# GpSimd's bias add, the column order of the 32x32 blocks and the order of two DMA reads in a post-norm linear-attention and gated-FFN layer

## The diff under test

Five things are changed together.

- GpSimd adds the bias once `den` of the turn is formed, beside VectorE's reciprocal, and no longer after the last `h_lo`.
- A block transpose now reads 32 neighbouring columns for each j (`j s`) where it read columns four apart (`s j`). The channel rows that result are in another order, so the rows of the proj, gate and up weights are loaded in that order.
- Batches 0, 1 and the last, which are transposed on TensorE, are written with turned columns by `att_of(turned=True)` and `normed_turned`; x1 in plain order is normalized once more, by a further `normed`, for batch 0 and for the last batch.
- In SyncE's program the write and read of att stand ahead of the copy of x1.
- The load of x for batch i+2 stands behind them.

```diff
--- before.py
+++ after.py
@@ -133,7 +133,7 @@
         proj_mm, r1_ok = signals("proj_mm", 2), signals("r1_ok", 2)
         st1_ok, mv1_ok, ve1_ok, rstd1_ok, x1_ok = (signal(f"{n}_ok") for n in ("st1", "mv1", "ve1", "rstd1", "x1"))
         x1T_mm, x1T_hi_ok, x1T_lo_ok = signals("x1T_mm", KC), signals("x1T_hi_ok", KC), signals("x1T_lo_ok", KC)
-        x1_copied = signal("x1_copied")
+        x1_copied, x1_first_ok, x1_last_ok = signal("x1_copied"), signal("x1_first_ok"), signal("x1_last_ok")
         x1_sq_ok, x1_away, x1T_in = signals("x1_sq_ok", KC), signals("x1_away", KC), signals("x1T_in", KC)
         att_sq_ok, att_away, attT_in = signals("att_sq_ok", KC), signals("att_away", KC), signals("attT_in", KC)
         gate_mm, up_mm = signals("gate_mm", NH), signals("up_mm", NH)
@@ -167,6 +167,10 @@
         @block.sync
         def _(sp):
+            def rows_turned(w):
+
+                return w.rearrange("(j s) k n -> s j (k n)", j=NG)
+
             def load_xT(b):
                 sp.wait_ge(xT_lo_ok, b)
                 sp.dma_start(xT_raw[:], xT[b]).then_inc(xT_in, 16)
@@ -195,14 +199,14 @@
                 if any_i or i >= 2:
                     sp.wait_ge(out_ok, i - 1)
                     sp.dma_start(out[i - 2], out_sb[:].rearrange("p t c -> p (t c)")).then_inc(stored, 16)
+                if any_i or 0 < i < NB - 1:
+                    write_blocks(i, att_sq, att_sq_ok, att_way, att_away)
+                    read_turned(i, att_way, att_away, attT_raw, attT_in)
+                    sp.wait_ge(r2_ok[1], i)
+                    sp.dma_start(x1[:], r1[:]).then_inc(x1_copied, 16)
                 if any_i or i + 2 < NB:
                     sp.wait_ge(xb_ok, i + 2)
                     sp.dma_start(x_raw[:], x[i + 2]).then_inc(x_in, 16)
-                if any_i or 0 < i < NB - 1:
-                    write_blocks(i, att_sq, att_sq_ok, att_way, att_away)
-                    sp.wait_ge(r2_ok[1], i)
-                    sp.dma_start(x1[:], r1[:]).then_inc(x1_copied, 16)
-                    read_turned(i, att_way, att_away, attT_raw, attT_in)
             sp.dma_start(xT_raw[:, 0, :], xT[0][:, 0, :]).then_inc(xT_half_in[0], 16)
             sp.dma_start(wq_raw[:], q_w).then_inc(wq_in, 16)
@@ -211,10 +215,10 @@
             sp.dma_start(consts[:], shape_consts).then_inc(consts_in, 16)
             sp.dma_start(x_raw[:], x[0]).then_inc(x_in, 16)
             sp.dma_start(bias_sb[:], bias.partition_broadcast(P)).then_inc(bias_in, 16)
-            sp.dma_start(wp_raw[:], proj_w).then_inc(wp_in, 16)
+            sp.dma_start(wp_raw[:], rows_turned(proj_w)).then_inc(wp_in, 16)
             load_xT(1)
-            sp.dma_start(wg_raw[:], gate_w).then_inc(wg_in, 16)
-            sp.dma_start(wu_raw[:], up_w).then_inc(wu_in, 16)
+            sp.dma_start(wg_raw[:], rows_turned(gate_w)).then_inc(wg_in, 16)
+            sp.dma_start(wu_raw[:], rows_turned(up_w)).then_inc(wu_in, 16)
             sp.dma_start(wd_raw[:], down_w).then_inc(wd_in, 16)
             sp.wait_ge(xb_ok, 1)
             sp.dma_start(x_raw[:], x[1]).then_inc(x_in, 16)
@@ -262,11 +266,11 @@
             xb_of(1)
             rstd_1(1)
             with pool.Fori(2, NB - 1) as i:
-                pool.wait_ge(h_lo_ok[NH - 1], i - 1)
+                pool.wait_ge(den_ok, i + 1)
                 xb_of(i)
                 rstd_2(i - 2)
                 rstd_1(i)
-            pool.wait_ge(h_lo_ok[NH - 1], NB - 2)
+            pool.wait_ge(den_ok, NB)
             xb_of(NB - 1)
             rstd_2(NB - 3)
             for n in range(2):
@@ -435,7 +439,7 @@
                 nc.vector.tensor_tensor(vk[:, :, P:NW], vkv[:, :, HP:HP + 1].to_broadcast([P, KC, HH]),
                                                    hcol.unsqueeze(1).to_broadcast([P, KC, HH]), ALU.mult).then_inc(vk_ok, 1)
-            def att_of(b):
+            def att_of(b, turned=False):
                 dve.wait_ge(num_mm, b + 1)
                 nc.vector.tensor_scalar(
@@ -443,6 +447,17 @@
                 dve.wait_ge(den_ok, b + 1)
                 nc.vector.reciprocal(rden[:], den[:]).then_inc(rden_ok, 1)
                 dve.wait_ge(rden_ok, b + 1)
+                if turned:
+
+                    for t in range(NT):
+                        for k in range(KC):
+                            last = nc.vector.tensor_tensor(
+                                att[:, t, k * P:(k + 1) * P].rearrange("p (u e j) -> p j u e", j=NG, e=HD),
+                                num_ps[:, t, k, 0:P].rearrange("p (j u e) -> p j u e", j=NG, e=HD),
+                                rden[:, t, k * HH:(k + 1) * HH].rearrange("p (j u) -> p j u", j=NG)
+                                .unsqueeze(3).to_broadcast([P, NG, HH // NG, HD]), ALU.mult)
+                    last.then_inc(att_ok, 1)
+                    return
                 for t in range(NT):
                     last = nc.vector.tensor_tensor(
                         att[:, t, :].rearrange("p (k n e) -> p k n e", k=KC, e=HD),
@@ -509,6 +524,14 @@
                 for t in tiles:
                     last = nc.vector.tensor_scalar(dst[:, t, :], r[:, t, :], mv[:, t, 0:1], rs[:, t:t + 1],
                                                    ALU.subtract, ALU.mult)
+                last.then_inc(ok, 1)
+
+            def normed_turned(dst, r, mv, rs, ok, tiles=range(NT)):
+
+                for t in tiles:
+                    last = nc.vector.tensor_scalar(dst[:, t, :].rearrange("p (k s j) -> p k j s", k=KC, j=NG),
+                                                   r[:, t, :].rearrange("p (k j s) -> p k j s", k=KC, j=NG),
+                                                   mv[:, t, 0:1], rs[:, t:t + 1], ALU.subtract, ALU.mult)
                 last.then_inc(ok, 1)
             def x1_of(b, dst):
@@ -550,7 +573,7 @@
             dve.wait_ge(wu_in, 16)
             rounded(wu_hi[:], wu_raw[:], w_hi_ok, 2)
             minus_hi(wu_lo[:], wu_raw[:], wu_hi[:]).then_inc(ffn_lo_ok[1], 1)
-            att_of(0)
+            att_of(0, turned=True)
             attT_lo_of(0)
             dve.wait_ge(wd_in, 16)
             rounded(wd_hi[:], wd_raw[:], w_hi_ok, 3)
@@ -560,16 +583,16 @@
             aggregated(st1, mv1, mv1_ok)
             variance(0, mv1, mv1_ok, ve1, ve1_ok)
             vk_of(1, A)
-            x1_of(0, x1)
+            dve.wait_ge(rstd1_ok, 1)
+            normed_turned(r2, r1, mv1, rstd1, x1_ok)
             dve.wait_ge(flag_mm, 1)
             nc.vector.reduce_sum(lo_flag[:], up_ps[0][0:1, 0:3], AX.X).then_inc(flag_ok, 1)
             x1T_lo_of(0, (gate_ps[1][:], up_ps[1][:]))
             def blocks_turned(sq, r, oks):
-
                 for k in range(KC):
                     nc.vector.transpose(sq[:, k, :].rearrange("p (j t s) -> p t j s", j=NG, t=NT),
-                                        r[:, :, k * P:(k + 1) * P].rearrange("p t (s j) -> p t j s", j=NG)).then_inc(oks[k], 1)
+                                        r[:, :, k * P:(k + 1) * P].rearrange("p t (j s) -> p t j s", j=NG)).then_inc(oks[k], 1)
             def x1_blocks(b):
                 dve.wait_ge(x1_ok, b + 1)
@@ -636,8 +659,10 @@
                 stats(st2, r2, 0)
                 stats(st2, r2, 1, st2_ok)
-            att_of(1)
+            att_of(1, turned=True)
             xT_lo_of(2)
+            normed(x1, r1, mv1, rstd1, x1_first_ok)
+            dve.wait_ge(x1_first_ok, 1)
             for i in (1, 2):
                 ffn_half(i)
                 attention_half(i)
@@ -656,9 +681,10 @@
             r1_of(i, pairs=True)
             for n in range(2):
                 dve.wait_ge(rstd1_pair[n], 1)
-                normed(x1_last, r1, mv1, rstd1, x1_pair[n], range(2 * n, 2 * n + 2))
+                normed_turned(att, r1, mv1, rstd1, x1_pair[n], range(2 * n, 2 * n + 2))
             r2_add(i - 1, 0, x1)
             x1T_lo_of(i, (A, B))
+            normed(x1_last, r1, mv1, rstd1, x1_last_ok)
             dve.wait_ge(r2_ok[0], i)
             stats(st2, r2, 0)
             r2_add(i - 1, 1, x1)
@@ -675,6 +701,7 @@
                 if j >= 1 and j + 1 < NH:
                     h_of(i - 1, j + 1)
                 h_lo_of(i - 1, j)
+            dve.wait_ge(x1_last_ok, 1)
             for t in range(NT):
                 dve.wait_ge(down_tile, t + 1)
                 nc.vector.scalar_tensor_tensor(
@@ -891,7 +918,7 @@
             num_of(1)
             pe.wait_ge(squares_ok[2], 1)
             mm(up_ps[0][0:1, 0:3], ones_col[:], lo_squares[:], start=True, stop=True).then_inc(flag_mm, 1)
-            x1T_of(0, x1, (gate_ps[1][:], up_ps[1][:]))
+            x1T_of(0, r2, (gate_ps[1][:], up_ps[1][:]))
             pe.wait_ge(flag_ok, 1)
             pe.reg_load(flag, lo_flag[:].bitcast(INT32))
             ffn_half(1)
@@ -910,7 +937,7 @@
                 for k in range(KC):
                     for t in (2 * n, 2 * n + 1):
                         last = nc.tensor.transpose((A, B)[k][:, t * P:(t + 1) * P],
```

(2 more changed lines are left out.)

## The program it belongs to

```python
def _layernorm(x, axis=-1, eps=1e-05):
    m = jnp.mean(x, axis=axis, keepdims=True)
    v = jnp.var(x, axis=axis, keepdims=True)
    return (x - m) / jnp.sqrt(v + eps)

def _L0_attn_ref(x, qkv_weight, proj_weight, proj_bias):   # x (16, 512, 256), H = 32, D = 8
    qkv = jax.nn.relu(jnp.einsum('bnc,oc->bno', x, qkv_weight)).reshape(B, N, 3, H, D)
    q, k, v = (qkv[:, :, 0], qkv[:, :, 1], qkv[:, :, 2])
    v_pad = jnp.concatenate([v, jnp.ones((B, N, H, 1), dtype=v.dtype)], axis=-1)
    vk = jnp.einsum('bnhe,bnhd->bhed', v_pad, k)
    vk_q = jnp.einsum('bhed,bnhd->bnhe', vk, q)
    proj_input = (vk_q[..., :D] / (vk_q[..., D:] + 1e-15)).reshape(B, N, C)
    return jnp.einsum('bnc,oc->bno', proj_input, proj_weight) + proj_bias

def _L0_ffn_ref(x, w_gate, w_up, w_down):                  # int32 weights / 127, HIDDEN = 768
    gate = jnp.einsum('bsd,hd->bsh', x, wg)
    up = jnp.einsum('bsd,hd->bsh', x, wu)
    h = jax.nn.silu(gate) * up
    return jnp.einsum('bsh,dh->bsd', h, wd)

x = _layernorm(x + _L0_attn_ref(x, qkv_weight, proj_weight, proj_bias), axis=-1)
x = _layernorm(x + _L0_ffn_ref(x, w_gate, w_up, w_down), axis=-1)
```

## Baseline

| | before |
|---|---|
| median of 3 runs | 555.2 us (555.19 to 559.64) |
| profiled execution: its time, its span | 555.09 us, 552.9 us |
| PE busy | 512.8 us (93%) |
| PE weight loads busy | 437.9 us (79%) |
| DVE (VectorE) busy | 480.2 us (87%) |
| ACT (ScalarE) busy | 224.3 us (41%) |
| POOL (GpSimd) busy | 73.0 us (13%) |
| mean granted TensorE clock | 0.997 |

### Its profile

How to read it: one execution, slowest core, us unless ns; L and a number is a source line. 1 busy time by engine, 2 the same in 40 slices (tenths; PEclk the granted TensorE clock), 3 DMA queues, 4 the chain that set the end, 5 groups by cost and what they waited for, 6 DMA issues and landing times.

```text
span 552.9 us, 9055 instructions
## 1 busy us (share of the span) xinstructions
PE 512.8 (93%) x3307; PEld 437.9 (79%) x3307; DVE 480.2 (87%) x991; ACT 224.3 (41%) x376; POOL 73.0 (13%) x57
## 2 busy tenths in 40 slices
PE   8879999898998989899898998989899898999895
PEld 5667888887887888788887888888788887888774
DVE  5788788989899898988989899898988989898886
ACT  3355425253442525425253442525425253432441
POOL 2020200102020010200102020010200102020011
PEclk9999999999999999999999999999999999999998
DMA  8411250534415244260434415144360434314111
GB/s 292 165 39 40 78 185 24 172 114 152 152 59 188 57 152 152 100 204 22 168 114 152 152 60 193 51 152 152 108 196 29 167 108 152 114 61 151 56 39 39
DMA packets 48302, 65.75 MB, mean 119 GB/s; under 512 B 2976, under 2 KB 32416, under 8 KB 48288
## 3 DMA queue, kind: packets, MB, share of 16 engines
q1 hardware_dynamic: 48288, 65.56, 35.9%
HBM read 35.14 MB, written 23.07 MB: 105 GB/s over the span
## 4 chain that ended last, share of the span: by engine, by line
DVE 42%; issue 42%; POOL 6%; PE 5%; DMA 2%; ACT 1%; SPq 0%; DVEq 0%; POOLq 0%
POOL rstd L241 5%; DVE out_sb L510 5%; DVE wg_raw L571 5%; DVE r L510 4%; DVE wu_raw L571 3%; DVE att L447 3%; DVE h_lo L407 3%; DVE x1T_lo L407 3%; DVE st L470 3%; DVE r L505 3%; DVE h L414 2%; DVE xT_lo L407 2%; PE up_ps L703 2%; DVE rden L444 2%; PE gate_ps L703 2%
## 5 line engine op out<-in xcount | busy, mean ns | idle before, releaser
L290 ACT ACTIVATE silu<-gate_ps 128x512 f32<-128x512 f32 x96 | 56.0, 588 | 114.3 <-PE gate_ps L703 114.3
L414 DVE SCALAR_TENSOR_TENSOR h<-up_ps,silu 128x512 f32<-128x512 f32 x96 | 66.1, 689 | 31.1 <-ACT silu L290 30.6
L285 ACT ACTIVATE h_hi<-h 128x512 fp32r<-128x512 f32 x96 | 60.7, 632 | 65.3 <-DVE h L414 65.3
L241 POOL TENSOR_TENSOR rstd<-ve,minus_half 128x4 f32<-128x4 f32 (+2 forms) x36 | 34.4, 954 | 399.0 <-DVE ve L482 399.0
L703 PE MATMUL gate_ps<-x1T_hi,wg_hi 128*128 128x512 f32 x192 | 75.6, 394 | 1.9 <-DVE x1T_lo L407 1.9
L703 PE MATMUL up_ps<-x1T_hi,wu_hi 128*128 128x512 f32 x192 | 75.8, 395 | 0.0
L703 PE MATMUL up_ps<-x1T_lo,wu_hi 128*128 128x512 f32 x192 | 75.3, 392 | 0.0
L703 PE MATMUL gate_ps<-x1T_lo,wg_hi 128*128 128x512 f32 x192 | 75.2, 392 | 0.0
L407 DVE TENSOR_TENSOR h_lo<-h,h_hi 128x512 fp32r<-128x512 f32 x96 | 64.0, 679 | 0.2
L282 ACT ACTIVATE kv<-abcd_ps 128x512 f32<-128x512 f32 x60 | 35.9, 601 | 58.0 <-PE abcd_ps L703 58.0
L741 PE MATMUL abcd_ps<-vk,qT 128*128 128x144 f32 x240 | 33.3, 292 | 24.2 <-DVE vk L435 22.3
(11 more groups left out here) (133 smaller groups left out, 1105.9 us busy)
## 6 DMA issues: line engine op xcount, KB each, us to landing
x_raw<-x_tok SPq DMA_DIRECT2D x16, 512.0 KB, 4.0
xT_raw<-x_chan SPq DMA_DIRECT2D x15, 512.0 KB, 4.4
out<-out_sb SPq DMA_DIRECT2D x15, 512.0 KB, 2.9
x_way<-wu_raw SPq DMA_DIRECT2D x28, 256.0 KB, 2.0
wd_raw<-x_way SPq DMA_DIRECT2D x28, 256.0 KB, 3.0
att_way<-wg_raw SPq DMA_DIRECT2D x28, 256.0 KB, 2.0
x<-r SPq DMA_DIRECT2D x14, 512.0 KB, 3.4
wkv_raw<-att_way SPq DMA_DIRECT2D x28, 256.0 KB, 4.0
```

Of the source, the lines that this page charges most:

```text
L241: nc.gpsimd.tensor_tensor(rs[:, tiles], ve[:, tiles], minus_half[:, tiles], ALU.pow).then_inc(rs_ok, 1)
L285: nc.scalar.activation(dst, src, ACT.Copy).then_inc(ok, 1)
L290: nc.scalar.activation(silu[:, j % 2, :], gate_ps[j % 2][:], ACT.Silu, scale=WSCALE).then_inc(silu_ok[j], 1)
L414: nc.vector.scalar_tensor_tensor(out=h[:, j, :], in0=up_ps[j % 2][:], scalar=WSCALE, in1=silu[:, j % 2, :], op0=ALU.mult, op1=ALU.mult).th ...
```

## Expected

The prediction took TensorE to bound the loop, idling only 1.72 us for vk. A loop gain of 20 to 22.4 us less 1 to 3 for the ends gave 533.5 to 538 us; it took 534, range 528 to 541.

## On the chip

The kernel now needs 4.3% less time.

The changed kernel takes 532.68 us (median of 4 runs, 531.51 to 535.58). The kernel before has a fourth run beside it now (559.33 us), and its median is 557.27 us (555.19 to 559.64). The ratio of the two is 0.9565, with a 95% interval of 0.9501 to 0.963: the change is 4.4% faster.

A forecast was written before the change was run, and what follows sets the result against it.

The forecast's parts named there:

- Step 1: At out_sb, ahead of vk: GpSimd's 2.40 us bias add stalls VectorE, so out_sb takes 3.52 us against 1.38.
- Step 2: Bias add moved beside VectorE's reciprocal stalls nothing; otherwise about 565 us (slower by over 1%: 0.04).
- Step 3: With block transposes as long as before, x1T_hi's DMA wait limits the gain to about 1.5 us a turn, 20 in all.
- Step 4: If neighbouring columns shorten the block transposes, a turn gains TensorE's whole 1.72 us wait for vk, at most 22.4 us in all.
- Step 5: At both ends, second norms of x1, about 1.4 us each, and perhaps slower turned-column writes: 1 to 3 us for both.
- Step 6: In SyncE's DMA order, the att reads and the x load have slack, with transposes shortened or not; no size given.

## Looking back

### Why the time came out where it was predicted, with two terms wrong inside it

**The main cause.** Before, the turn was set by VectorE. Its ring, from the rstd of the first normalization through the norm, the x1 transposes, the DMA or out_sb and vk, den, the att products, the att transposes and r2 to the first h, took 20.4 us (257.15 to 277.53), and the rest of the turn 12.8. With half of the add taken out, out_sb was 1.11 us shorter and so was the turn, by 1.10. The change takes two separate things out of this ring. One is 2.14 us of out_sb, which took 3.52 us under GpSimd's 2.40 us add and takes 1.38 without it. The other is 0.8 us from each of two pairs of 32x32 transposes, 2.07 and 2.13 us before, 1.30 after. The ring to h is now 18.1 us (250.92 to 269.04), TensorE works without an idle tag through the 11 turns measured, and the turn is 30.94 us in place of 33.13. So 3.7 us of VectorE's work are gone and 2.19 arrive, because VectorE now waits: 0.54 us for TensorE ahead of vk and 0.78 us for the second half of x1T in the turn shown. With the move of the add alone the turn was 32.33 us (0.80 less); with all of the change but the move it was 31.75 (1.37 less). The sum of these, 2.17, is the whole gain of 2.19. With the old order of the DMA reads put back the turn was 0.15 us longer, so I take nearly all of the 1.37 us as the transposes'; they were not put back by themselves. The shorter transposes and not the removed collision are the larger part.

**Step 1, the stall of out_sb comes from the bias add: right.** With half of the add in the old place the add was 1.12 us shorter and out_sb 1.11 us shorter, and the turn fell to 32.03 us. The Trainium skill, "SBUF — State Buffer", section "SBUF: two separate sides", calls the port pair that VectorE and GpSimd share "an exclusive lock, not a bandwidth split"; by that the loser waits for the whole instruction, and the trace agrees: the norm that began with the add, at 263.08, took 2.55 us in place of 0.40 and ended 0.15 us after the add did.

**Step 2, beside the reciprocal the add stalls nothing: right.** That was the way in which the kernel could have become slower, at 565 us. The add now runs across the reciprocal (0.95 us) and the att products (1.42 us), and both take what they took without it. The same section of the Trainium skill says that VectorE meets the lock in a two-port mode, or with two SBUF inputs while GpSimd's instruction reads SBUF. The att products read one input from PSUM and one from SBUF, and the trace agrees: 1.42 us with and without the add.

**Step 3, without shorter transposes the turn gains 1.5 us: wrong.** It gained 0.80. I let the read of x1T land when it had landed before. But out_sb now ends 2.1 us earlier, so its 512 KB store is issued 4.74 us after the start of the x1 transposes and not 6.84 us after it, right behind the read of x1T. Over the 11 turns the second half of that read takes 3.54 us with the add moved alone, 3.20 in the kernel before, and 3.04 with the store held back until the read has landed. With the store held back, the turn was 31.84 us: 0.49 less, as the read was 0.50 less, and 1.29 us of the forecast 1.5. What the other 0.2 are stays open. In the kernel before the stalled out_sb had kept the store out of the way: it was issued at 266.45 and the second half of x1T was in ScalarE's hands at 266.73. In the changed kernel the store is as early, and the same read takes 3.50 us, but the transposes start all of it 0.8 us earlier and TensorE shows no wait for it.

**Step 4, shorter transposes only add what is left up to 1.72 us: mis-sized.** I had them as a top-up of 0.2 us. They stand twice in the ring, 1.6 us in all, and gave 1.37 us a turn with the stall still there. Also 1.72 was no cap. It is the idle time that the profile counts from the modelled end of the last matmul (265.32). Starts follow each other by 0.12 us there, so the next one was due at 265.16 and came at 267.04: 1.88 us. The other 0.3 us of the 2.19 are spread over the matmuls as slightly shorter steps between starts (0.11 us among the sixteen that read vk, 0.15 among gate and up); what causes them was not traced. Over the loop and the tail the two profiled executions give 26.4 us of gain (between the first st_seen copy and the end: 552.9 - 58.98 against 530.6 - 63.10) where I had 20 to 22.4 for the loop.

**Step 5, the two ends cost 1 to 3 us: mis-sized.** The first st_seen copy came 4.1 us later. The added norm of the first batch is 1.4 of it (TensorE's wait for the first h was 1.66 us, and 0.24 without that norm). The att products with turned columns are 0.55 us longer for the first batch (eight instructions, 1.97 us, where four took 1.42) and 0.58 for the second (2.00 us). About 1.6 us come from the clock of this one execution, told below: with the add put back in its old place, and with the reads in their old order, the granted clock was 1.00 from 15 to 25 us, and the first copy came at 61.36 and 61.54 us. 26.4 - 4.1 = 22.3 us is the difference of the two spans: the two errors, 4 to 6 us too little gain and 1 to 3 us too little cost, cancelled for the most part. That the time came out within 2 us of the 534 forecast is therefore in part luck. The terms as the prediction has them add up to 533.8 to 538.2 us, not 533.5 to 538, which changes nothing.

**Step 6, the order of the DMA reads has slack: right.** With the old order put back the kernel took 530.75 us, and its interval of the ratio, 0.9442 to 0.9581, overlaps that of the change. In the profiled executions the changed kernel loses 1.6 us in its second turn (32.54 us, where the old order has 30.94): the second half of the x1T read takes 4.95 us there and 2.88 with the old order. The order alone does not make it, since the changed kernel without its two added norms has the new order too, with 3.27 us and 30.94 in that turn. What made this read late stays open.

**Why the transposes became shorter.** The source of each is read 16 bytes apart before (1.07 us for 512 columns of one instruction on average) and from neighbouring columns after (0.69). The output side, the shapes and the count are the same. The Trainium skill, "SBUF — State Buffer", section "Door 1: The DMA port swizzle", speaks of lines of 16 bytes and of a penalty for each access that goes to a new line, with at least two hits a line needed to hide it. Reads 16 bytes apart hit a line once; the trace agrees with the penalty. The same note of the Trainium skill gives 4 fp32, which is 16 bytes, as a stride that is still free; here it cost 0.38 us an instruction, and the measurement decides. That nothing else in the blocks matters was not tried by itself.

### What to carry over

Draw the ring of waits that sets the turn, and count each instruction as often as it stands in it: a kind of instruction that appears twice is worth twice its saving, even where TensorE shows only one idle tag. When a stall is removed, look at what the stalled engine released next: here a store that came 2.1 us earlier in the turn ran into the read that was the next limit. An engine's idle tag is too short by the modelled tail of its last instruction, and small waits vanish in it; compare the distances of starts.

### What the runs showed of the hardware

A norm of VectorE that ran into GpSimd's add of 2.40 us took 2.49 to 2.55 us in place of 0.40 in all 13 turns of the kernel before. The changed kernel keeps one such collision, at its start: an add begins at 38.23 and takes 2.35 us, the first of the four turned norms of the first batch begins at 38.30 and takes 2.53 us, and the four take 3.51 us together (3.40 for the plain ones before the change). TensorE waits 1.6 us for them. What moving this add would give was not tried.

A read stride of 16 bytes makes a 32x32 block transpose of VectorE over 512 fp32 columns 1.07 us long; neighbouring columns make it 0.69 us. A stride of 16 bytes on the write side of a norm cost less: two of 256 columns took 0.83 us where two plain ones took 0.73.

The granted clock of TensorE in the first 25 us differs between executions. Rows of the changed kernel for 15 to 20 and 20 to 25 us (PE busy, granted clock, DMA share, GB/s):

```profile
15.00:20.00 5.00, 2.87 (x37) 0.88 0.75 286
20.00:25.00 5.00, 5.00 (x26) 0.78 0.19 73
```

The kernel before had 1.00 in both stretches. TensorE had been idle for 1.45 us ahead of 18.28 in the changed kernel and for 1.16 us in the one before. But the changed kernel with the old order of the reads had the same 1.45 us idle and kept 1.00 there, so this idle time alone does not decide it. At 0.78 TensorE stands at the lower of its two levels, 1.2 GHz, for part of the stretch; q of the second batch ended 1.6 us later than before.
